# Layer 0's bias by TensorE, and an earlier first quarter of the adjacency

### What is the reference?

```python
h = relu(layernorm(x))                     # layer 0
x = x + (adj @ h) @ weight + bias
h = relu(layernorm(x))                     # layer 1, three steps
for _ in range(3):
    a = adj @ h
    z = sigmoid(lin(cat(a, a), w3) + lin(h, u3))
    r = sigmoid(lin(cat(a, a), w4) + lin(h, u3))
    v = tanh(lin(cat(a, a), w5) + lin(r * h, u5))
    h = (1 - z) * h + z * v
x = x + h
```

### What was edited?

The bias becomes part of the sum that the projection builds in PSUM. One row of `bias_row` holds it, the other 127 are zero; `first_row` is a 128x128 matrix whose first row is ones. Eight matmuls of 512 columns, a high and a low part for each of four banks, open the banks, and the projection adds to them. They stand among the turns with which TensorE starts. The load of the bias moves from SyncE's queue to ScalarE's and shrinks from 128 rows to one. GpSimd's additions are gone. The adjacency's first quarter is loaded before the second half of row 0's x; ScalarE splits it before `norm_first(0, 0)`, and VectorE makes `adj_lo` of it and the first two `nat_lo` before it turns to the second half.

```diff
@@ sync
             load_x(0, 0)
+            load_adj(0)
             load_x(0, 1)
-            for k in range(T):
+            for k in range(1, T):
                 load_adj(k)
-            sp.dma_start(bias_row[:], l0_bias.partition_broadcast(P)).then_inc(bias_row_loaded, 16)
@@ gpsimd
-            def add_bias(s, b):
-
-                pool.wait_ge(xn_ready, T * s + HALF * (b + 1))
-                for t in range(b * HALF, (b + 1) * HALF):
-                    ins = pool.tensor_tensor(xs[s][:, t, :], xs[s][:, t, :], bias_row[:], ALU.add)
-                ins.then_inc(xb_ready, 1)
-
+            pool.wait_ge(bias_hi_ready, 1)
+            pool.tensor_tensor(bias_lo[:], bias_row[:], bias_hi[:].bitcast(F32),
+                               ALU.subtract).then_inc(bias_lo_ready, 1)
             pool.wait_ge(consts_ready, 1)
             inverse_std(0, 0)
             inverse_std(0, 1)
             adj_rest(2)
-            pool.wait_ge(bias_row_loaded, 16)
-            add_bias(0, 0)
             inverse_std(1, 0)
             weight_rest(pool, W0)
-            add_bias(0, 1)
             inverse_std(1, 1)
-
-            pool.wait_ge(nat_lo_ready, T * 2)
-            add_bias(1, 0)
-            add_bias(1, 1)
             inverse_std(2, 0)
@@ tensor
-                                 start=(k == 0 and i == HIHI and t % HALF == 0),
+                                 start=False,
...
-            WARM_TURNS, BRIDGING_TURNS = 24, 6
+            WARM_TURNS, BRIDGING_TURNS = 8, 6
             pe.wait_ge(ident_ready, 1)
             for _ in range(WARM_TURNS):
-                pe.transpose(ps_v[0][:, 0:P], ident[:], ident[:])
-            pe.wait_ge(adj_loaded[0], 16)
+                pe.transpose(ps_r[0][:, 0:P], ident[:], ident[:])
+
+            def bias_part(s, b, part, start):
+                return pe.matmul(proj_bank[s][b][:].rearrange("p (t d) -> p t d", d=D), first_row[:],
+                                 part[:].unsqueeze(1).to_broadcast([P, HALF, D]), start=start, stop=False,
+                                 skip_group_check=True)
+
+            pe.wait_ge(first_row_ready, 1)
+            for part, ready in ((bias_hi, bias_hi_ready), (bias_lo, bias_lo_ready)):
+                pe.wait_ge(ready, 1)
+                for s in range(ROWS):
+                    for b in range(J):
+                        bias_part(s, b, part, part is bias_hi)
+            pe.wait_ge(var_ready, 1)
             for _ in range(BRIDGING_TURNS):
-                pe.transpose(ps_v[0][:, 0:P], ident[:], ident[:])
+                pe.transpose(ps_r[0][:, 0:P], ident[:], ident[:])
@@ scalar
+            act.wait_ge(bias_cleared, 1)
+            act.dma_start(bias_row[0:1, :], l0_bias.partition_broadcast(1)).then_inc(bias_row_loaded, 16)
             act.wait_ge(ident_ready, 1)
             act.activation(table_probe[:], ident[:, 0:1], ACT.Sigmoid)
+            act.activation(first_row[:], ident[:, 0:1].to_broadcast([P, P]), ACT.Copy).then_inc(first_row_ready, 1)
+            act.wait_ge(bias_row_loaded, 16)
+            act.activation(bias_hi[:], bias_row[:], ACT.Copy).then_inc(bias_hi_ready, 1)
+            split_adj(0)
             norm_first(0, 0)
-            split_adj(0)
             norm_first(0, 1)
             split_adj(1)
@@ vector
             def residual(s, b):
-                dve.wait_ge(xb_ready, J * s + b + 1)
...
+            dve.memset(bias_row[:], 0.0).then_inc(bias_cleared, 1)
             for b in range(J):
                 norm_stats(0, b)
                 norm_var(0, b)
                 norm_eps(0, b)
                 center(0, b * HALF)
                 center(0, b * HALF + 1)
-            center_rest(0, 0)
-            center_rest(0, 1)
-            adj_rest(0)
+                if b == 0:
+                    adj_rest(0)
+                    center_rest(0, 0)
+                    center_rest(0, 1)
             center_rest(0, 2)
             center_rest(0, 3)
             adj_rest(1)
```

More of the change, by code:

```diff
@@ L89, in adjacency_blocks_kernel @@
         ident = sb("ident", [P, P])
+        first_row = sb("first_row", [P, P], F32R)
+        bias_row = sb("bias_row", [P, D])
+        bias_hi = sb("bias_hi", [P, D], F32R)
+        bias_lo = sb("bias_lo", [P, D], F32R)
         minus_half = sb("minus_half", [P, HALF])
-        bias_row = sb("bias_row", [P, D])
         bias_raw = sb("bias_raw", [P, 2, 3, J])
@@ L118, in adjacency_blocks_kernel @@
         gate_bias_ready = sem("gate_bias_ready")
-        stats_ready, var_ready, vareps_ready, rstd_ready, shift_ready, xn_ready, xb_ready, x2_ready = (
-            sem(f"{k}_ready") for k in ("stats", "var", "vareps", "rstd", "shift", "xn", "xb", "x2"))
+        stats_ready, var_ready, vareps_ready, rstd_ready, shift_ready, xn_ready, x2_ready = (
+            sem(f"{k}_ready") for k in ("stats", "var", "vareps", "rstd", "shift", "xn", "x2"))
+        bias_cleared, first_row_ready, bias_hi_ready, bias_lo_ready = (
+            sem(k) for k in ("bias_cleared", "first_row_ready", "bias_hi_ready", "bias_lo_ready"))
         adj_done, proj_done, turned = sem("adj_done"), sem("proj_done"), sem("turned")
```

### What did one profiled run look like?

The page is one execution under the profiler, slowest core; times in us unless marked ns, Lnnn a source line. Parts: engine busy times, 40 slices in busy tenths (PEclk is TensorE's granted clock), DMA queues, the critical chain, the costliest instruction groups (busy, mean ns, idle before and its releaser), DMA issues.

```text
span 148.2 us, 2561 instructions; the slowest of 8 cores (147.2 to 148.2 us)
## 1 busy us (share of the span) xinstructions
PE 140.1 (95%) x670; PEld 116.6 (79%) x670; DVE 108.0 (73%) x225; ACT 76.0 (51%) x138; POOL 30.2 (20%) x48
## 2 busy tenths in 40 slices
PE   4879999999999999999999999999999999999990
PEld 4746989788876888888888888888888888888980
DVE  0799979979479896886858959179493594464883
ACT  4183336566489533764346734458344393133640
POOL 1139959539100022000400003100013000000000
PEclk9999999999999999999999999999999999999999
DMA  3999300810400003120121100211002111030004
GB/s 102 209 276 331 113 4 0 117 27 2 71 7 0 0 9 88 49 52 18 34 72 53 54 6 17 76 53 53 18 5 72 53 51 35 0 142 7 0 0 142
DMA packets 8990, 8.96 MB, mean 60 GB/s; under 512 B 2064, under 2 KB 6288, under 8 KB 8976
## 3 DMA queue, kind: packets, MB, share of 16 engines
q1 hardware_dynamic: 8032, 7.48, 17.1%
q0 software_dynamic: 944, 1.31, 4.8%
HBM read 4.59 MB, written 1.05 MB: 38 GB/s over the span
## 4 chain that ended last, share of the span: by engine, by line
PE 78%; DVE 7%; DMA 5%; issue 4%; ACT 2%; POOL 1%; DVEq 1%; ACTq 0%; POOLq 0%
PE ps_a L339 22%; PE ps_z L350 6%; PE ps_z L349 6%; PE ps_z L348 6%; PE ps_v L348 6%; PE ps_v L350 6%; PE ps_v L349 6%; PE ps_r L339 4%; PE ps_r L350 3%; PE ps_r L349 3%; PE ps_r L348 3%; DMA w_sum<-gate_weights 3%; PE ps_z L363 2%; DMA xs<-x 2%; PE ps_v L363 2%
## 5 line engine op out<-in xcount | busy, mean ns | idle before, releaser
L319 POOL DMA_DIRECT2D staging<-staging x16 | 8.0, 507 | 66.9 <-DVE staging L774 66.9
L572 ACT ACTIVATE a_hi<-ps_a 128x512 fp32r<-128x512 f32 x14 | 8.2, 597 | 17.5 <-PE ps_a L339 17.5
L339 PE MATMUL ps_a<-adj_hi,nat_hi 128*128 128x512 f32 x56 | 15.7, 393 | 1.1 <-ACT adj_hi L544 1.1
L737 DVE TENSOR_TENSOR a_lo<-ps_a,a_hi 128x512 fp32r<-128x512 f32 x14 | 9.4, 686 | 8.4 <-ACT a_hi L572 8.4
L339 PE MATMUL ps_a<-adj_lo,nat_hi 128*128 128x512 f32 x56 | 15.3, 393 | 0.2 <-DVE adj_lo L674 0.2
L339 PE MATMUL ps_a<-adj_hi,nat_lo 128*128 128x512 f32 x56 | 15.2, 390 | 0.0
L800 DVE TENSOR_TENSOR r<-ps_r,hu 128x512 f32<-128x512 f32 x12 | 8.2, 691 | 9.0 <-PE ps_r L350 9.0
L606 ACT ACTIVATE r<-r,gate_bias 128x512 f32<-128x512 f32 x12 | 8.3, 722 | 11.2 <-DVE r L800 11.2
L339 PEld LDWEIGHTS ps_a<-adj_hi,nat_hi 128*128 128x128 f32 x56 | 10.3, 188 | 3.9 <-issue 1.9
L824 DVE TENSOR_TENSOR v<-v,z 128x512 f32<-128x512 f32 x10 | 6.9, 694 | 8.3 <-ACT v L634 8.3
L339 PEld LDWEIGHTS ps_a<-adj_lo,nat_hi 128*128 128x128 f32 x56 | 10.3, 188 | 2.7 <-issue 0.7
(11 more groups left out here) (109 smaller groups left out, 339.0 us busy)
## 6 DMA issues: line engine op xcount, KB each, us to landing
staging<-staging SPq DMA_DIRECT2D x48, 32.0 KB, 1.9
xs<-x SPq DMA_DIRECT2D x4, 256.0 KB, 5.3
staging<-adj_t SPq DMA_DIRECT2D x4, 256.0 KB, 6.4
outs<-xs SPq DMA_DIRECT2D x32, 32.0 KB, 1.9
w_sum<-gate_weights SPq DMA_DIRECT2D x3, 256.0 KB, 8.2
w_sum<-gate_weights POOLq DMA_DIRECT2D x3, 256.0 KB, 4.5
w_sum<-u_weights SPq DMA_DIRECT2D x2, 256.0 KB, 8.1
staging<-staging POOLq DMA_DIRECT2D x16, 32.0 KB, 1.8
```

The lines of the kernel that those rows point to most:

```text
L319: pool.dma_start(landed_square(e, (e + 2) % G), state_square(e, (e + 2) % G)).then_inc(opposite_moved[c], 16)
L339: return pe.matmul(mix_bank[q][j][:], rows[s][:, k, tile(j)], columns[:, k, :], start=start, stop=stop, skip_group_check=True)
L572: act.activation(to, sums, ACT.Copy).then_inc(a_hi_ready, 1)
L737: dve.tensor_tensor(to, sums, high.bitcast(F32), ALU.subtract).then_inc(a_lo_ready, 1)
```

### How fast was the old version?

| | before |
|---|---|
| median time of 3 runs | 149.99 us (149.9 to 151.64) |
| profiled execution's own time | 149.74 us |
| its span, slowest core | 148.2 us |
| PE busy | 140.1 us, 95% |
| DVE busy | 108.0 us, 73% |
| ACT busy | 76.0 us, 51% |
| POOL busy | 30.2 us, 20% |
| share of the chain that ended last | PE 78%, DVE 7%, DMA 5%, issue 4% |

### What happened to the run time?

The edit cost 1.2% of the run time.

| | before | after |
|---|---|---|
| median time of 7 runs | 149.98 us | 152.25 us |
| ratio to before | | 1.012, 95% interval 1.0077 to 1.0163 |
| span, slowest core | 148.2 us | 149.7 us |
| spans of the other cores | 147.2 to 148.1 us | 148.7 to 149.6 us |
| PE busy | 140.1 us | 141.3 us |

The change made the kernel 1.2% slower (0.8% to 1.6%), 1.8 us of 150. The ratio and its interval are worked out from the fast runs alone (in the slow one, of 171.15 us, the cores of one die had a granted clock of 0.82 to 0.86), and the ratio is not the quotient of the two medians.

The account below looks back on a forecast made before the run. TensorE was taken to set the time from 10 us on, its first long stretch waiting through adj_hi on VectorE's second-half statistics. The sum was 149.99 + 2.0 = 152.0 us; the prediction was 152.1 us, range 151.1 to 154.0.

Parts of the forecast that it names:

- a delay of 2.0 us in the first product: TensorE's first long stretch, 18 matmuls, starts at 12.1 instead of 10.15 us; 2.0 us added to 149.99 us.
- Statistics near 8.2, nat_hi at 10.55, adj_hi at 11.35, second quarter at 12.1, end of the stretch near 16.1 us.: Row 0's second half through the first product: statistics 2.05 us later than 6.14 us, each later step pushed back in turn.
- This lies in VectorE's order.: Before the second half's statistics VectorE makes the first adj_lo and two nat_lo, so they start 2.05 us later.
- Eight bias matmuls at 0.23 us each, 1.8 us, at no cost.: TensorE's start: they replace warm-up turns at the dense stretch's rate, free if the bias lands early.
- The first quarter starts near 7.2 us.: First product: the first quarter's six matmuls start there instead of at 8.3 us, but TensorE then waits.
- TensorE idle for 3.5 us, with a risk of a lower clock, 1.7 us more.: Idle from 8.6 us; if the clock then falls from 2.4 to 1.2 GHz for a few microseconds, 153.7 us.
- No later idle time of TensorE can take the delay up.: After the first product: TensorE, busy 5.00 of 5.00 us between 20 and 25 us, passes on the full 2.0 us.
- the removal of GpSimd's additions: GpSimd's bias additions are off the chain of waits, so dropping them adds no gain to the sum.
- The rival to the forecast: Not slower, 150.0 us: the 1.1 us head start and GpSimd's freed time let row 1 and gate weights catch up; no separate chance.

### Why the prediction came out as it did

The forecast was 152.1 us, from a delay of 2.0 us in the first product. Measured were 152.25 us and a ratio of 1.012, so about 1.8 us.

**The main cause is that the normalisation of row 0's second half starts 2 us later.** VectorE now makes the rest of the adjacency's first quarter (0.68 us) and two rests of the normalised x (0.88 us, with 0.49 us of waiting) before the second half's statistics. These begin at 8.19 instead of 6.14 us. ScalarE makes the adjacency's second quarter only behind them, and TensorE's long stretch starts at 12.12 instead of 10.15 us. The new order alone, with the bias left on GpSimd, took 1.013 of the time before; the bias alone, with the old order, 1.003, with an interval that reaches 1.

Two more things add to the measured time, and they pull in opposite directions. Of the 2 us only 1.5 are left at the end of the profiled run (149.7 against 148.2 us), because what follows is shorter with the bias on TensorE. And in four of the six runs that count, the slowest core had a granted clock of 0.982 to 0.985 and took 1.0 to 1.4 us more than the slowest in the profile. That the median came within 0.2 us of the forecast is therefore in part luck: the sum kept 0.5 us too much and had nothing for the clock, which stood in the range only.

- *Statistics near 8.2, nat_hi at 10.55, adj_hi at 11.35, second quarter at 12.1, end of the stretch near 16.1 us.* Held on the slowest core: 8.19, 10.55, 11.36, 12.12, and a_hi, which needs the stretch's first half, at 16.09 us. The matmuls themselves run until 16.44 us (14.46 us before).
- *This lies in VectorE's order.* Held, but it was not the only limit. With VectorE's order undone and the loads left as changed, the second half of x, now third in the queue, let VectorE begin its statistics only at 7.5 to 7.8 us on four cores, and the slowest span was 149.6 us, as long as in the change but for 0.1 us; cores where the statistics began by 6.2 us had spans of 147.7 us, no longer than before. The ratio was 1.007 all the same: its ten runs took 150.89 to 151.70 us, about as long as the two runs of the change without a lower clock (151.21 and 151.32 us), and none of them had a core with a mean granted clock under 0.993. The loads alone in their new order, in the kernel before, cost 0.7%. With VectorE's and ScalarE's order kept and the loads undone the ratio was 1.027, as VectorE then waited 2.60 us for the quarter. The prediction left the arrival of the loads out.
- *Eight bias matmuls at 0.23 us each, 1.8 us, at no cost.* The term was mis-sized: they took 0.43 us each and held TensorE from 4.90 to about 8.4 us. In the change this is hidden, since TensorE still waited 0.75 us for adj_hi afterwards. With the order undone it is not: the second quarter then started at 11.85 us on the slowest core with no idle time ahead of it. The dense stretch's rate was taken for an engine that had just started and paused. (The row named for it, 18 matmuls from 9.60 us on in 4.42 us, gives 0.25 us each; 0.23 us is the time from start to start. It is 16 of these 18, not all, that come behind 10.15 us.) The Trainium skill, page "TensorE: Matmul & The Clock Gate", section "Wait — 56ns, not 53.3ns?", has 426.7 ns from start to start for 512 columns at 1.2 GHz. By that rule the 0.43 us is the 1.2 GHz level, and the trace's durations agree, though its granted-clock column reads 1.00 there.
- *The first quarter starts near 7.2 us.* Missed in the change: 9.58 us on the slowest core, 7.97 at the earliest, behind the bias matmuls. Without them it did start at 7.02 us on one core, and that gained nothing: the work behind it was not ready.
- *TensorE idle for 3.5 us, with a risk of a lower clock, 1.7 us more.* In the profiled run of the change the wait ahead of the second quarter was 0.75 us on the slowest core and at most 1.92 us, as the bias matmuls moved the first quarter back into the gap, and the granted clock read 1.00. The risk came true all the same in four of six runs, on one core each, at 1.0 to 1.4 us. No trace of these four was kept, so where in the span their clock fell is not shown. With the order alone it is: TensorE idled 2.93 us on one core, the granted clock then averaged 0.60 to 0.64 for 4.4 us (0.982 over the span), and that core's projection started at 17.95 us, 1.2 us or more behind six of the other seven cores.
- *No later idle time of TensorE can take the delay up.* Failed: the delay shrank from 1.97 us at the second quarter to 1.5 us in the spans. The prediction put the removal of GpSimd's additions at nothing, because they were off the chain and TensorE was busy for 5.00 of 5.00 us beside them, but a busy share of 1 does not show how closely the matmuls follow each other. From the start of row 0's projection to the end of the span the median core took 133.3 us before and 132.6 us after. The kernels with only the order or only the loads changed, where GpSimd still adds the bias, took 133.1 and 133.3 us, and the four others with the bias on TensorE 132.6 to 132.9 us, so it is the bias. About 0.2 us of it is in row 1's projection, 3.05 us or more on 22 of the 24 cores with GpSimd's additions and 2.87 us on all 40 without. How the additions reach TensorE is not shown. Beside them VectorE's small `vareps` (128x2) took 0.64 and 0.69 us, where the same two took 0.17 and 0.16 us without, and its a_lo for row 1 began 0.18 us behind the start of that projection instead of 0.40 us ahead of it. On the slowest core a second place shrank: the step from the update gate's first matmul to the candidate's took 2.95 us before (39.51 to 42.46) and 2.81 after (41.17 to 43.98). There the candidate's weights were only 1.15 us later than before (VectorE's rest at 42.67 instead of 41.52 us) while TensorE was 1.66 us later, so a short pause closed.

The rival to the forecast, that GpSimd's freed time and the first quarter's head start would let the kernel catch up to 150.0 us, fell in its size: the bias on TensorE gave back about 0.5 us of the 2.0 us, and the first quarter started at 9.58 instead of 8.26 us on the slowest core.

### What carries over to other kernels?

When work is moved ahead on an engine that goes in program order, price what it pushes back: here a quarter that could start early stood ahead of the half on which the other three quarters hung. A first piece that starts early gains nothing unless the second is ready when it ends, and the idle time between them may cost clock as well. Loads and program order must be changed together, and each checked alone, since here each of them suffices to hold the same tile back. Work off the chain, beside an engine that is always busy, can still cost that engine time; compare its matmuls from start to start. And look at each core's clock in all the runs: the profile is of one run, and here it was one without the loss that four of six had.

### What did the runs show of the hardware?

- After a start with 8 turns and a pause of 1.05 us, TensorE worked at 0.43 us for 512 columns until about 10 us on the slowest core, while its granted clock was given as 1.00; in the kernel with the order alone the same drop in rate, after 2.93 us of idle time, was given as 0.64 and 0.60. The trace of the change has no clock record before 9.95 us on that core. So at the start of a kernel the durations tell the rate and the granted clock does not.
- A core with a mean granted clock under 0.99 turned up in 8 of 8 runs of the two kernels in which TensorE waited longest ahead of the second quarter (up to 2.93 and 2.94 us), in 4 of 6 of the change (up to 1.92 us), and in none of 30 runs of the three kernels in which TensorE, in the profiled run, never idled for more than 0.74 us between the first product's matmuls. In the kernel before it was 9 of 37. The length of the wait does not decide it alone: after 2.94 us one core kept its clock, and after 2.34 us another lost it.
- Of three 256 KB loads issued one behind the other on SyncE's queue, the third let its waiting engine go at times that differed by core: 6.65 to 7.66 us in the kernel with the loads alone, and at 7.67 us on the slowest core of the one with the loads undone, with all 16 DMA engines nearly always busy (share 0.84 to 1.00 between 5 and 8 us on the eight cores of the latter). What decides which core is served late was not looked for.
